# Layer 1 of a four-layer graph network: two of a group's four additions placed ahead of VectorE's wait for the edge weights

## The chip, the cores and the metric

One core of a Trainium2 chip runs the whole program. The metric is the device time of one execution in microseconds; lower is better.

## The reference

Four message-passing layers follow each other on 3125 nodes with 160 features (64 scalars and 32 vectors of three components) and 100000 edges. Before each layer the rows are normalised. The change lies in layer 1, which computes per edge a set of 224 weights from 64 edge scalars, multiplies them with the features of the source node, and sums the products at the destination node:

```python
h = jnp.maximum(_layernorm(x, axis=-1), 0.0)
hid = jax.nn.silu(edge_scalars @ fc_w1 * _inv(R))
w = hid @ fc_w2 * _inv(FC_HID)
w1, w2, w3, w4, w5 = jnp.split(w, [64, 128, 160, 192], axis=-1)
es = h_s[edge_src]
ev = h_v[edge_src]
m_s1 = w1 * es * e0
m_s2 = w4 * jnp.einsum('eci,ei->ec', ev, e1) * _inv(3)
m_v1 = (w2 * es)[:, :, None] * e1[:, None, :]
m_v2 = w3[:, :, None] * ev * e0[:, :, None]
m_v3 = w5[:, :, None] * jnp.cross(ev, e1[:, None, :]) * _inv(2)
agg_s = jax.ops.segment_sum(mid_s, edge_dst, num_segments=n) * inv_nn
agg_v = jax.ops.segment_sum(mid_v, edge_dst, num_segments=n) * inv_nn
```

The other three layers gather, sum and mix in a similar way, without weights per edge.

## The kernel before

Edges are sorted into slots of 128, one tile each, so that a tile holds edges of one block of 25 destination nodes. Four tiles are a group; layer 1 has 228 groups. Nine groups (`TURN`) and the work on one tile of 125 nodes make one turn of a hardware loop; there are 25 node tiles, and three groups run ahead of the first turn. Each engine has its own written-out program (`block.gpsimd`, `block.scalar`, `block.tensor`, `block.vector`), and semaphores join them. Nothing is scheduled: the order of the code is the order on the engine.

In layer 1 a group n goes through these steps.

- GpSimd gathers the 128 source rows of each of its four tiles from DRAM with one indirect DMA each (L614, `gather`) into one of three slots of `rows_x`. It first waits until VectorE has freed the slot (`slot_free`).
- TensorE turns the edge scalars (L1079, `turn_wide`), ScalarE copies them (L798), TensorE makes the hidden layer (L1090), ScalarE applies Silu (L809), and TensorE multiplies with the second matrix into PSUM banks 4 and 5 (L1101), which raises `w_ready`. These weights have one buffer: L1101 waits for `msg_ready` of the group before.
- VectorE (`edges_of` in `block.vector`) waits for the gathered rows and writes the one-hot of the destinations, times the four edge attributes (`make_hot`: L1320, L1323). An empty instruction (L1463) frees the slot of the group before. Then it waits for `w_ready` and forms the products of weights and rows: L1469, L1472 and five calls of `weigh` (L1455). The last raises `msg_ready`.
- TensorE scatters: the one-hot times the products goes to PSUM, tiles 0 and 1 to bank 0 (`scatter(n, s, 0)`), tiles 2 and 3 to bank 1 (L935, L936, L939), two groups later than the weights. Each bank's scatter waits for the additions that have emptied it (`added`).
- VectorE adds the four results to the running sums in SBUF (`add(n, at, t)`, L1303, t = 0 to 3). An even t waits for the bank's scatter (`scattered`), and each waits for the addition before it.

So in iteration n TensorE does: scatter n-2 bank 0, hidden layer n, scatter n-2 bank 1, weights n, transposes n+1. VectorE does: one-hot n, products of n, with the four additions of n-2 between them.

The node tile of a turn is turned by TensorE behind groups 1 and 2 of it (L953 to L958, L963) and mixed with the layer's matrices behind group 3 (L971, L972, L915, L916); at group 5 VectorE adds the new rows and takes their statistics (L1489 to L1337).

Of the kernel before, what the change touches and what calls it, by code (L numbers as in the profile page):

```python
# [61 lines left out]
def program(nc, a, out):  # L62
    with ExitStack() as ctx:
# [98 lines left out]
        def repeat(ap, dim, n):  # L162

            shape = list(ap.shape)
            shape[dim] = n
            return ap.broadcast_to(shape)

        def three(ap):

            return ap.rearrange("p (c n) -> p c n", n=V)  # L170
# [112 lines left out]
        def bank(n, lo=0, hi=BANK, rows=P):  # L283
            return psum[0:rows, n * BANK + lo:n * BANK + hi]
# [97 lines left out]
        def wait_for(eng, s, n):  # L382

            if not (isinstance(n, int) and n <= 0):
                eng.wait_ge(s, n)
# [30 lines left out]
        def group_at(i, g):  # L416

            return i * TURN + (AHEAD + g), g % SLOTS, i * (TURN // SLOTS) + (1 + g // SLOTS + 1)
# [714 lines left out]
        def _(dve):  # L1133
# [138 lines left out]
            for layer in range(4):  # L1272
# [17 lines left out]
                def places(first, n):  # L1290
                    _, at = nc.values_load_multi_w_load_instructions(
                        where_to[:, bass.ds(first * GROUP, n * GROUP)], engines=[mybir.EngineType.DVE],
                        min_val=0, max_val=(BLOCKS - 1) * F,
                        skip_runtime_bounds_check_because="made on the chip as min(block, BLOCKS - 1) * F with block a count")
                    return [at[k:k + GROUP] for k in range(0, n * GROUP, GROUP)]

                def add(n, at, t):

                    if t % 2 == 0:
                        dve.wait_ge(scattered, n * 2 + (2 * groups + t // 2 + 1))  # L1300
                    wait_for(dve, added, n * 4 + (4 * groups + t))
                    blk_sums = sums[0:high, bass.ds(at[t], F)]
                    tt(blk_sums, blk_sums, bank(t // 2, F * (t % 2), F * (t % 2) + F, high), ALU.add).then_inc(added, 1)  # L1303

                def add_all(n, at, s):
                    for t in range(GROUP):
                        add(n, at, t)
                        if t == 2 and layer != 1:

                            dve.engine_nop().then_inc(slot_free[s], 1)  # L1310

                def make_hot(i, g):
                    n, s, times = group_at(i, g)
                    dve.wait_ge(x_ready[s], times * 64 + 64 * THIRDS * layer)
                    third = (1 + g // SLOTS) % SLOTS
                    r = rec[:, third, s * GROUP:(s + 1) * GROUP, :]
                    hs = hot[:, s, :, 0:high].rearrange("p t (k n) -> p t k n", k=kinds)

                    eq = hs[:, :, 4, :] if kinds == 5 else one_hot[:, s, :, 0:wide]
                    tt(eq, repeat(r[:, :, 1:2], 2, wide),  # L1320
                       repeat(iota_row[:, 0:wide].rearrange("p (o n) -> p o n", o=1), 1, GROUP), ALU.is_equal).then_inc(eq_ready, 1)
                    dve.wait_ge(eq_ready, n + (groups + 1))
                    tt(hs[:, :, 0:4, :], repeat(eq.rearrange("p t (o n) -> p t o n", o=1), 2, 4),  # L1323
                       repeat(r[:, :, 2:6].rearrange("p t (k o) -> p t k o", o=1), 3, wide), ALU.mult).then_inc(hot_ready, 1)
# [105 lines left out]
                elif layer == 3:  # L1430

                    dve.wait_ge(n_rows, ranks)

                    def turn(i, edges, cur, prev):
                        for g in range(TURN):
                            if edges:
                                n, s, _ = group_at(i, g)
                                if s == 0:
                                    at = places(n - 1, SLOTS)
                                make_hot(i, g)  # L1440
                                add_all(n - 1, at[s], (s - 1) % SLOTS)
                            elif cur and g == 0:
                                add_all(GROUPS - 1, places(GROUPS - 1, 1)[0], (GROUPS - 1) % SLOTS)
                            if cur and g == 6:
                                dve.wait_ge(n_gated, i + NTILES)
                                tt(fin[0:NT, 0:F], st_h[0:NT, :], relu[0:NT, :], ALU.add).then_inc(n_fin, 1)

                                wait_for(dve, stored, i * 16 - 16)
                                dve.wait_ge(n_fin, i + 4 * NTILES)
                                tt(x_new[0:NT, :], fin[0:NT, 0:F], st_x[0:NT, :], ALU.add).then_inc(n_new, 1)  # L1450
                else:
                    wps = psum[:, 4 * BANK:6 * BANK].rearrange("p (t c) -> p t c", t=GROUP)

                    def weigh(o, rows, lo, n):
                        return tt(o, rows, repeat(wps[:, :, lo:lo + V].rearrange("p t (o n) -> p t o n", o=1), 2, n), ALU.mult)  # L1455

                    def edges_of(i, g, at):

                        n, s, _ = group_at(i, g)
                        make_hot(i, g)  # L1460
                        if not (isinstance(n, int) and n == 0):

                            dve.engine_nop().then_inc(slot_free[(s - 1) % SLOTS], 1)  # L1463
                        dve.wait_ge(w_ready, n + 1)
                        r = rows_x[:, s, :, :]
                        m = msg[:, s, :, :]
                        rv = r[:, :, S:F].rearrange("p t (c n) -> p t c n", n=V)
                        pieces = m[:, :, S + F:MSG].rearrange("p t (q n) -> p t q n", n=V)
                        tt(m[:, :, 0:S], r[:, :, 0:S], wps[:, :, 0:S], ALU.mult)  # L1469
                        if at:  # L1470
                            add(n - 2, at, 0)
                        tt(m[:, :, F:F + S], r[:, :, 0:S], wps[:, :, S:2 * S], ALU.mult)  # L1472
                        if at:
                            add(n - 2, at, 1)
                        weigh(m[:, :, S:F].rearrange("p t (c n) -> p t c n", n=V), rv, 128, 3)
                        if at:
                            add(n - 2, at, 2)
                            add(n - 2, at, 3)
                        weigh(pieces[:, :, 0:1, :], rv[:, :, 0:1, :], 160, 1)
                        weigh(pieces[:, :, 4:6, :], rv[:, :, 1:3, :], 160, 2)  # L1480
                        weigh(pieces[:, :, 1:3, :], rv[:, :, 1:3, :], 192, 2)
                        weigh(pieces[:, :, 3:4, :], rv[:, :, 0:1, :], 192, 1).then_inc(msg_ready, 1)

                    def turn(i, edges, cur, last):
                        for g in range(TURN):
                            if cur and g == 5:
                                dve.wait_ge(n_gated, i)
                                vecs = three(fin[0:NT, 96:192])
                                stt(vecs, repeat(gate[0:NT, S:96].rearrange("p (o n) -> p o n", o=1), 1, 3), 1.0, vecs, ALU.add, ALU.mult  # L1489
                                    ).then_inc(n_scaled, 1)  # L1490

                                dve.wait_ge(n_rows, i + (ranks - 1))
                                tt(x_new[0:NT, 0:S], st_x[0:NT, 0:S], gate[0:NT, 0:S], ALU.add)
                                dve.wait_ge(n_scaled, i)
                                tt(x_new[0:NT, S:F], st_x[0:NT, S:F], fin[0:NT, 96:192], ALU.add).then_inc(n_new, 1)
                                new_stats(i + ranks)
                            if edges:
                                n, s, _ = group_at(i, g)
                                if s == 0:
                                    at = places(n - 2, SLOTS)  # L1500
                                edges_of(i, g, at[s])
                            elif g == 0:

                                at = places(GROUPS - 2, 2)
                                for k in range(2):
                                    add_all(GROUPS - 2 + k, at[k], None)
                                dve.engine_nop().then_inc(slot_free[(GROUPS - 1) % SLOTS], 1)
# [5 lines left out]
                else:  # L1513
                    at = places(0, 2)
# [49 lines left out]
```

## Time and profile before

| what | value |
|---|---|
| time, median of 3 runs | 8011.08 us (7988.36 to 8039.31) |
| the profiled execution | 7991.15 us, span of the core 7989.4 us |
| TensorE, VectorE, GpSimd busy | 62%, 61%, 65% of the span |
| layer 1 | about 3700 to 5105 us of the span |

The busy shares are means over stages that differ: layer 1 alone has TensorE busy for 1229.88 of 1400 us. The profile names for each engine what ended its idle time; a row of the form "A <- B" says that A was released by B.

### The profile page before, as it was taken

Reading aid. Unit: us, or ns where it says so; the run is one execution under the profiler, and the core shown is the slowest. Engines: PE = TensorE matmul, PEld = TensorE weight load, DVE = VectorE, ACT = ScalarE, POOL = GpSimd, SP = SyncE. Lnnn points to the kernel's source line nnn. Section 1 sums busy time; section 2 is a strip of 40 time slices with the busy share of each in tenths; the row PEclk is TensorE's granted clock in tenths of the full one; section 3 lists DMA queues with packets and bytes.
Section 4 is the critical chain, followed back from the end, with each engine's and each line's share of the span. In section 5 each row is a group of like instructions: output and inputs, shape, how many; then the busy total and the mean of one; then the engine's idle time right before and its main releaser. Section 6 shows DMA issues by size and latency. Waiting matters only on the chain.

```text
span 7989.4 us, 100502 instructions
## 1 busy us (share of the span) xinstructions
PE 4958.0 (62%) x26618; PEld 3150.2 (39%) x26618; DVE 4905.9 (61%) x10772; ACT 1031.9 (13%) x3078; POOL 5232.5 (65%) x5570
## 2 busy tenths in 40 slices
PE   6447440255555455566888888676777766666665
PEld 1001000233334333344555555455555544444444
DVE  8999992155545455566777777467777776444443
ACT  0000000000110001011333333211111111001100
POOL 0778776777777777756666666465555553777775
PEclk9555555566666666678999999677777776555655
DMA  6000001222222222243333333522222224333335
GB/s 203 4 4 2 4 4 19 57 58 60 61 62 59 58 63 60 61 53 67 80 78 81 79 78 78 56 56 49 49 51 50 51 50 43 94 94 93 94 94 62
DMA packets 522656, 483.22 MB, mean 60 GB/s; under 512 B 350752, under 2 KB 429918, under 8 KB 520670
## 3 DMA queue, kind: packets, MB, share of 16 engines
q0 software_dynamic: 225280, 329.68, 20.4%
q1 hardware_dynamic: 284310, 144.74, 7.4%
q10 hardware_dynamic: 13000, 8.00, 0.3%
q8 instruction: 31, 0.51, 0.0%
q14 instruction: 35, 0.29, 0.0%
HBM read 405.94 MB, written 76.11 MB: 60 GB/s over the span
## 4 chain that ended last, share of the span: by engine, by line
POOL 25%; PE 22%; issue 19%; DMA 16%; DVE 14%; DVEq 2%; SPq 0%; POOLq 0%; ACT 0%; another core or an unknown queue 0%; ACTq 0%
POOL common L614 10%; POOL slots_src L583 8%; POOL slots_dst L583 7%; DMA late<-slots_dst 5%; DVE sums L1303 5%; DVE late L1373 3%; DMA late<-in_attrs 3%; DMA common<-table,late 3%; PE psum L936 3%; PE psum L935 3%; PE psum L1101 2%; PE psum L942 2%; DMA common<-table,common 2%; DMA common<-slots_src 2%; PE psum L996 2%
## 5 line engine op out<-in xcount | busy, mean ns | idle before, releaser
L942 PE MATMUL psum<-common 128*125 128x160 f32 (+1 forms) x5472 | 1466.1, 431 | 2212.9 <-DVE sums L1303 1918.6
L614 POOL DMA_INDIRECT common<-table,common x1824 | 1781.2, 977 | 1051.9 <-issue 520.1
L614 POOL DMA_INDIRECT common<-table,late x1824 | 1746.8, 958 | 933.2 <-issue 495.7
L942 PEld LDWEIGHTS psum<-common 128*125 128x125 f32 (+1 forms) x5472 | 1192.2, 267 | 2548.2 <-DVE sums L1303 2018.1
L1303 DVE TENSOR_TENSOR sums<-sums,psum 125x160 f32 (+2 forms) x3648 | 1160.6, 318 | 415.6 <-PE psum L942 104.8
L583 POOL DMA_INDIRECT slots_src<-late x784 | 880.0, 1122 | 275.1 <-issue 230.9
L583 POOL DMA_INDIRECT slots_dst<-late x784 | 760.3, 970 | 266.2 <-issue 215.7
L1320 DVE TENSOR_TENSOR common<-common,iota_row 128x100 f32<-128x100 f32 x456 | 119.0, 261 | 1166.2 <-DMA common<-table,common 1133.0
L907 PE MATMUL psum<-sums,upto_b 128*128 128x504 bf16 x392 | 235.2, 600 | 494.1 <-DVE sums L1228 494.1
L1320 DVE TENSOR_TENSOR late<-late,iota_row 128x128 f32<-128x128 f32 (+1 forms) x456 | 127.2, 279 | 668.9 <-DMA common<-table,late 660.1
L1164 DVE TENSOR_TENSOR sums<-sums,iota_row 128x504 bf16<-128x504 f32 x784 | 497.1, 673 | 0.2
L935 PE MATMUL psum<-late,common 128*96 128x64 f32 x1824 | 336.8, 267 | 171.2 <-DVE sums L1303 166.0
L936 PE MATMUL psum<-late,common 128*32 128x160 f32 x1824 | 428.2, 317 | 0.0
L935 PEld LDWEIGHTS psum<-late,common 128*96 128x96 f32 x1824 | 247.2, 165 | 357.7 <-DVE sums L1303 217.9
L1455 DVE TENSOR_TENSOR late<-common,psum 128x128 f32<-128x128 f32 (+2 forms) x1140 | 383.7, 386 | 0.0
L907 PEld LDWEIGHTS psum<-sums,upto_b 128*128 128x128 bf16 x392 | 40.8, 104 | 789.0 <-DVE sums L1228 789.0
L1373 DVE TENSOR_TENSOR late<-psum,late 125x1536 f32<-125x1536 f32 x200 | 341.5, 1749 | 3.5 <-PE psum L987 2.8
L939 PE MATMUL psum<-late,common 128*32 128x96 f32 x5472 | 339.8, 262 | 0.0
L1385 DVE TENSOR_REDUCE late<-late 125x48 f32<-125x3072 f32 x100 | 335.3, 3353 | 3.4
L972 PE MATMUL psum<-mix,common 32*125 32x160 f32 (+1 forms) x900 | 328.6, 455 | 0.0
L1367 DVE TENSOR_TENSOR late<-psum,late 125x1024 f32<-125x1024 f32 x200 | 239.3, 1217 | 140.7 <-PE psum L996 140.7
L971 PE MATMUL psum<-mix,common 128*125 128x160 f32 (+1 forms) x900 | 320.9, 450 | 2.8 <-ACT common L708 2.8
(221 smaller groups left out, 7565.9 us busy)
## 6 DMA issues: line engine op xcount, KB each, us to landing
late<-slots_dst SPq DMA_DIRECT2D x152, 420.0 KB, 3.4
slots_dst<-late SPq DMA_DIRECT2D x1, 32025.0 KB, 92.7
common<-table,common POOLq DMA_INDIRECT x1824
common<-table,late POOLq DMA_INDIRECT x1824
late<-in_attrs SPq DMA_DIRECT2D x49, 544.0 KB, 5.0
slots_src<-late POOLq DMA_INDIRECT x784
slots_dst<-late POOLq DMA_INDIRECT x784
common<-slots_src SPq DMA_DIRECT2D x152, 36.0 KB
```

Of the source, the lines that this page charges most:

```text
L583: pool.indirect_dma_start(out=slots, out_offset=bass.IndirectOffsetOnAxis(ap=to[:, s, j:j + 1], axis=0), in_=stage[:, s, j, :], in_offset= ...
L614: pool.indirect_dma_start(out=rows_x[:, s, t, :], out_offset=None, in_=table[layer], in_offset=bass.IndirectOffsetOnAxis(ap=rec[:, third, ...
L935: mm(o[0:96, 0:S], hs[:, V:P], m[:, F:F + S], start=opens, stop=False, skip_group_check=True)
L936: mm(o[96:P, :], hs[:, 0:V], m[:, 0:F], start=opens, stop=True, skip_group_check=True)
L939: last = mm(three(o[c * V:c * V + V, S:F]), hs[:, V + c * V:2 * V + c * V], piece, start=False, stop=True, skip_group_check=True)
L942: last = mm(o[0:high, :], hot[:, s, t, 0:high], rows_x[:, s, t, :], start=opens, stop=True, skip_group_check=True)
L972: last = mm(o[:, 0:cols], g_hi[:, at], mix_at(layer, k, P, V, 0, cols), start=False, stop=(k == kinds - 1), skip_group_check=True)
L1164: tt(in_b[:, s], repeat(blk.rearrange("p (q c) -> p q c", q=4)[:, :, bass.ds(quad, 1)], 2, BUCKETS), repeat(iota_row[:, 0:BUCKETS].rearran ...
L1303: tt(blk_sums, blk_sums, bank(t // 2, F * (t % 2), F * (t % 2) + F, high), ALU.add).then_inc(added, 1)
L1373: last = tt(prod[0:NT, :].rearrange("p (m w d u) -> p m w d u", m=3, d=2, u=V)[:, :, :, d, :], repeat(part_of[c][:, d * BANK:d * BANK + BA ...
L1385: reduce(b_red[0:NT, S:F].rearrange("p (m w) -> p m w", m=3)[:, :, (c - 4) * 16:(c - 3) * 16], prod[0:NT, :].rearrange("p (m w u) -> p m w ...
L1455: return tt(o, rows, repeat(wps[:, :, lo:lo + V].rearrange("p t (o n) -> p t o n", o=1), 2, n), ALU.mult)
```

## The change

Additions 0 and 1 of group n-2 move from behind the first and the second product of group n to a place ahead of the wait for the weights of group n. Additions 2 and 3 stay behind the third product.

```diff
                             dve.engine_nop().then_inc(slot_free[(s - 1) % SLOTS], 1)
+                        if at:
+
+                            add(n - 2, at, 0)
+                            add(n - 2, at, 1)
                         dve.wait_ge(w_ready, n + 1)
...
                         tt(m[:, :, 0:S], r[:, :, 0:S], wps[:, :, 0:S], ALU.mult)
-                        if at:
-                            add(n - 2, at, 0)
                         tt(m[:, :, F:F + S], r[:, :, 0:S], wps[:, :, S:2 * S], ALU.mult)
-                        if at:
-                            add(n - 2, at, 1)
                         weigh(m[:, :, S:F].rearrange("p t (c n) -> p t c n", n=V), rv, 128, 3)
```

On VectorE, from the instruction that frees a slot to the third product of the same group (`sums` are the running sums, `late` holds the products, `common` the gathered rows; L1469 and L1472 are L1473 and L1474 after the change):

```order
 L1463 ISA
-L1469 TENSOR_TENSOR late<-common,psum 128x4x64 [waits w_ready]
-L1303 ISA [waits added,scattered]
-L1303 TENSOR_TENSOR sums<-sums,psum 128x160
-L1472 TENSOR_TENSOR late<-common,psum 128x4x64
-L1303 ISA [waits added]
-L1303 TENSOR_TENSOR sums<-sums,psum 128x160
+L1303 ISA [waits added,scattered]
+L1303 TENSOR_TENSOR sums<-sums,psum 128x160
+L1303 ISA [waits added]
+L1303 TENSOR_TENSOR sums<-sums,psum 128x160
+L1473 TENSOR_TENSOR late<-common,psum 128x4x64 [waits w_ready]
+L1474 TENSOR_TENSOR late<-common,psum 128x4x64
```

Both additions now stand between the one-hot and the wait for the weights, side by side.

TensorE's order is the same before and after. From the transposes of one iteration to the weights it reads:

```order
L1079 MATMUL psum<-ident,late 128x128 x2
L935 MATMUL psum<-late,common 96x64 [waits added]
L936 MATMUL psum<-late,common 32x160
L939 MATMUL psum<-late,common 32x96 x3
L935 MATMUL psum<-late,common 96x64
L936 MATMUL psum<-late,common 32x160
L939 MATMUL psum<-late,common 32x96 x3
L1089 ISA [waits es_copied]
L1090 MATMUL psum<-late,small 128x256
L935 MATMUL psum<-late,common 96x64 [waits added]
```

The first L935 waits for addition 1 of the group before (its bank 0), the last for addition 3 (bank 1).

## Rows read from the trace of the kernel before

**Rows 1.** Who waited for whom, 3700 to 5105 us: us in total, times, longest.

```profile
DVE late L1469 <- PE psum L1101: 343.2, 200, 9.8
PE psum L935 <- DVE sums L1303: 166.0, 178, 3.3
DVE late L1320 <- DMA common<-table,late: 26.0, 19, 4.0
```

**Rows 2.** Two stretches: length, busy us of each engine, granted clock, DMA share, GB/s.

```profile
4346.14:4400.72 54.58, 48.13 (x502) 29.85 (x500) 39.21 (x126) 17.94 (x50) 34.77 (x36) 1.00 0.32 79
...
5001.15:5055.74 54.59, 44.14 (x403) 26.57 (x398) 32.21 (x105) 15.38 (x42) 28.91 (x31) 0.80 0.91 66
```

**Rows 3.** VectorE in a plain group, in order of time: start, us, what.

```profile
4306.30 0.42 DVE L1469 TENSOR_TENSOR late<-common,psum 128x256 f32<-128x256 f32 x1 [1.26 <-PE psum L1101]
4306.63 0.31 DVE L1303 TENSOR_TENSOR sums<-sums,psum 128x160 f32 x1
...
4307.20 0.31 DVE L1303 TENSOR_TENSOR sums<-sums,psum 128x160 f32 x1
...
4307.43 0.55 DVE L1455 TENSOR_TENSOR late<-common,psum 128x384 f32<-128x384 f32 x1
...
4307.89 0.76 DVE L1303 TENSOR_TENSOR sums<-sums,psum 128x160 f32 x2
...
4308.57 1.14 DVE L1455 TENSOR_TENSOR late<-common,psum 128x128 f32<-128x128 f32 x4
...
4309.63 0.28 DVE L1320 TENSOR_TENSOR late<-late,iota_row 128x128 f32<-128x128 f32 x1
...
4309.95 0.69 DVE L1323 TENSOR_TENSOR common<-late 128x512 f32<-128x512 f32 x1
...
4311.90 0.42 DVE L1469 TENSOR_TENSOR late<-common,psum 128x256 f32<-128x256 f32 x1 [1.26 <-PE psum L1101]
```

**Rows 4.** TensorE in the same group, and at L935 behind the high transpositions.

```profile
4306.18 0.44 PE L1079 MATMUL psum<-ident,late 128*128 128x128 f32 x2
...
4307.56 0.38 PE L935 MATMUL psum<-late,common 128*96 128x64 f32 x2 [0.95 <-DVE sums L1303]
...
4309.50 0.30 PE L935 MATMUL psum<-late,common 128*96 128x64 f32 x2
...
4310.82 1.03 PE L1101 MATMUL psum<-small,late 64*128 64x224 f32 x8
...
4329.98 0.38 PE L935 MATMUL psum<-late,common 128*96 128x64 f32 x2 [0.51 <-DVE sums L1303]
```

**Rows 5.** GpSimd's gathers by line, 3700 to 5105 us: busy, mean ns, idle before.

```profile
L614 POOL DMA_INDIRECT common<-table,late x904 | 868.2, 960 | 524.2 <-DVEq L1463 263.1 <-issue 244.0 <-DMA late<-slots_dst 17.1
```

**Rows 6.** Gathers behind a mixing in order of time, and VectorE's wait for one.

```profile
4350.58 0.94 POOL L614 DMA_INDIRECT common<-table,late  x1 [6.35 <-DVEq L1463]
4353.68 1.25 POOL L614 DMA_INDIRECT common<-table,late  x1 [2.16 <-issue]
...
4361.50 0.95 POOL L614 DMA_INDIRECT common<-table,late  x1 [0.30 <-issue]
...
4364.59 0.29 DVE L1320 TENSOR_TENSOR late<-late,iota_row 128x128 f32<-128x128 f32 x1 [0.28 <-DMA common<-table,late]
...
4365.26 1.17 POOL L614 DMA_INDIRECT common<-table,late  x1 [0.30 <-issue]
```

**Rows 7.** VectorE's first product in the three groups around a mixing.

```profile
4334.32 0.42 DVE L1469 TENSOR_TENSOR late<-common,psum 128x256 f32<-128x256 f32 x1 [1.25 <-PE psum L1101]
...
4343.89 0.42 DVE L1469 TENSOR_TENSOR late<-common,psum 128x256 f32<-128x256 f32 x1 [5.19 <-PE psum L1101]
...
4349.68 0.42 DVE L1469 TENSOR_TENSOR late<-common,psum 128x256 f32<-128x256 f32 x1
```

**Rows 8.** The chain that ended last, at the start of layer 1.

```profile
3703.31 1.87 PE psum L1101 x8
```

## The prediction

> **What bounds the kernel now.** The page puts the edge work of layer 1 (lines 1469, 1455, 1101, 935) between 3700 and 5105 us. I read first who waited for whom there [rows 1]: VectorE stood 343.2 us before L1469 until TensorE had made the weights (200 of 228 groups), and TensorE stood 166.0 us before its first scatter matmul L935 until VectorE's additions L1303 had landed (178 times). Two engines that wait for each other form a loop, so the next view is the stretches of one turn, nine groups and one node tile [rows 2]: the 21 turns between 3801 and 4947 us take 54.58 us each, as the one shown, with TensorE busy 48.1 us at full clock; only what follows, where the DMA share is 0.91 instead of 0.32, looks different.
>
> One plain group lasts 5.60 us [rows 3], from one L1469 (4306.30) to the next (4311.90). Its loop: the weights come; VectorE runs product, addition 0, product, addition 1, which ends at 4307.20 + 0.31 = 4307.51; TensorE, whose transposes L1079 began at 4306.18 and which then had nothing it was allowed to do, starts the scatter of bank 0 at 4307.56 [rows 4]; from there it is continuous work (bank 0, hidden layer, bank 1 at 4309.50, weights at 4310.82) until VectorE's next product at 4311.90: 4.34 us. So 1.26 + 4.34 = 5.60, and the two products and two additions before L935 are on the path. At the other end VectorE has idled 1.26 us [rows 3].
>
> **The change, part by part.** Nothing is added or removed: per group the same instructions, no DMA, no queue but VectorE's. (a) The two additions stand behind the one-hot work and the empty instruction that frees a slot, so GpSimd's release isn't delayed by them. What they wait for (the scatter of bank 0 of group n-2) ended before 4309.50, while they now begin near 4310.6: no new wait. (b) TensorE's scatter of bank 0 no longer waits. How soon L935 can follow the transposes is an estimate: the eight matmuls of L1101 take 1.03 us, 0.13 each, so two transposes hold TensorE for some 0.27 us, not the 4307.56 - 4306.18 = 1.38 of now. That is 1.11 us less (the row's own idle, counted from a modelled end, gives 0.95 as the lower bound), a TensorE cycle of **4.49 us**. The second scatter waits for addition 3; without the moved pair that ends 1.9 us after the weights (starts 0.33, 0.34 and 0.46 apart, then 0.76), and TensorE, whose transposes start 0.12 ahead of VectorE's product, gets to it at -0.12 + 0.27 + 1.94 = 2.1 (1.94 from 4307.56 to 4309.50). It holds by 0.2 us. (c) VectorE: interleaved, the block from L1469 to L1455 takes 1.13 us, of which a product takes 0.33 and an addition 0.23 from start to start. Two additions side by side take 0.68 (4307.89 to 4308.57), since the second waits for the first. VectorE's own cycle is now 5.60 - 1.26 - 0.08 (an overlap that the idle time hid) = 4.26, and becomes 4.26 - 0.45 + 0.68 = **4.49 us**.
>
> For the start of an addition the Trainium skill has another rule: "VectorE: DVE Perf Modes", section "The DRAIN you can't avoid", says that an operation starts only when the pipe has emptied and that a semaphore between two costs nothing extra. By that the pair would cost as much side by side as interleaved, and (c) would be 4.26. The trace disagrees: starts lie 0.33 us apart behind a product of 0.42 us and the pair needs 0.68 against 0.46 [rows 3].
>
> (d) What is late next is the **gather**. GpSimd issues four per group, each 0.96 us busy [rows 5] with 0.30 us between: (868.2 + 244.0 + 17.1)/904 = 1.249 us each (the 17.1 us are gaps put down to the records), so **5.0 us per group**, more than either engine. Its spare time now is the 263.1 us in which it waited for a slot [rows 5], mostly once a turn: the mixing of a node tile holds TensorE, the slots are full, and the gathers restart late (6.35 us of idle, [rows 6]). A gather that starts while VectorE writes the one-hot (L1323, both inputs in SBUF) is longer: 1.17 us at 4365.26 against 0.95 [rows 6], with L1323 from 4364.91 (0.32 behind L1320) to 4365.60. Back to back gathers meet that more often, so I take 5.1 us where gathers rule.
>
> The Trainium skill has this as a lock: "SBUF — State Buffer", section "Who interferes with whom", says that a VectorE operation with two SBUF inputs and a GpSimd operation that reads SBUF exclude each other. The 1.17 us agrees; the rule by itself would let every fourth gather lose up to the 0.69 us of L1323.
>
> **The sum, over one turn.** I count from the weights of the group ahead of the mixing, 4334.32 = 0 [rows 7]. Mixing: the next weights come at 9.57, before and after; TensorE never waited in it. Then comes the group with the new node rows' statistics, in which VectorE is never idle: before it ended at 15.36; now 15.36 - 0.45 + 0.68 = 15.6, 0.2 later. TensorE's scatter starts behind addition 1 at about 15.7, so the next weights are at 15.7 + 4.34 = 20.1. The first gather behind the pause started at 16.26 [rows 6] and is released 0.45 earlier, 15.8; the fourth starts at 19.6, and its data are seen some 3 us behind that (4361.50 to 4364.59), at 22.6; VectorE wants them at 20.1 + 3.33 - 0.45 = 23.0. So the next weights are used at 20.1 + 4.49 = 24.6; from there gathers rule, with data at 27.7, 32.8 and 37.9, and 4.49 - 2.88 = 1.6 us for the one-hot and the pair: 29.3, 34.4, 39.5. The group with the low transpositions, which never waited, has at most the 0.2 us of TensorE that hid behind addition 1: about 5.4, 44.9. The one with the high transpositions was 5.6 with 0.51 idle [rows 4]: 5.0 now, 49.9. The turn is **49.9 instead of 54.58, 4.7 us less**. In 7 of the 21 turns, each third one, the second of these gathers has 2.16 us of idle ahead of it (4353.68, [rows 6]); today the slots hide that, then it pushes what follows by some 1.8: such turns give 3.0.
>
> 14 x 4.7 + 7 x 3.0 = 87 us. Ahead of the first node tile 14 plain groups go from 5.6 to 5.1: 7 us. Four groups behind the last undisturbed turn give 2; behind them the DMA share is 0.91 and GpSimd gets only 31 of 36 gathers into the same time [rows 2]: the data are the limit, and nothing is won. Layers 0, 2 and 3 don't change. **96 us in all.** The profiled execution took 7991.15 us: 7895. The median of the three runs shown, 8011.08, lies 20 us above it, and I forecast against the median with part of that: **7912 us**. About 1% (80 us) is what a measurement of this kernel can tell from no change; the forecast is just beyond.
>
> **Rivals.** First, *TensorE's wait goes whole*: if gathers kept ahead, a turn would be 9.57 + 5.4 + 5.0 + 6 x 4.49 = 46.9, 7.7 less, 21 times, and 14 x 1.11 at the start: 177 us, about 7830. GpSimd's 36 x 1.249 = 45.0 us of issue in a turn would just allow it, but it stands still with full slots in the mixing, some 5 us even then, and 45 + 5 is more than 46.9.
>
> Second, *gathers grow dearer*: if every group loses 0.3 us to the one-hot writes, or the 2.16 us pause comes every turn, a turn saves 2 to 3 us: 45 to 65 us, near 7960. For it: the 1.17 us and the pause stand in the trace. Against: GpSimd's mean is 0.96, and 0.95 the plain value.
>
> Third, *slower through TensorE's clock*. In this stretch 2.4 GHz is granted throughout (1.00 in [rows 2]), but the first groups of the layer ran partly at 1.2 GHz, where the eight matmuls of L1101 take 1.87 us [rows 8] instead of 1.03 (the last row of [rows 2] has a mean of 0.80). If the new rhythm, in which both engines wait for data together, lets the clock fall, TensorE's 4.34 us become 4.34 x 1.82 = 7.9 and a group at least 8.1 instead of 5.1. It decides from a share of 96/(228 x 3.0) = 14% of the groups; at 30% the kernel would be near 8110. Against it: the pauses of TensorE get shorter, 0.6 us in a plain group for 1.1, and the longest by this sum is 1.7 us, behind the mixing.
>
> Fourth, *it does nothing*: the additions would still be waited for, or the loop lie elsewhere. The 166.0 us of TensorE behind L1303 speak against it.
>
> **How the numbers follow.** Forecast (gain 70 to 125): 0.62. Dearer gathers: 0.20. Whole gain: 0.08. Slower by the clock: 0.05. Nothing: 0.05. The range leaves out the clock, half of nothing and the far end of the whole gain: 7850 to 7985. Faster by over 1%: most of the forecast and the whole gain, 0.60; within 1%: the smaller gains, 0.34; slower 0.06.
>
> **What would show it.** In the changed profile the idle before L935 behind L1303 falls from 166 to below 60 us, remaining mainly in the group behind the mixing; VectorE's wait for the weights falls from 343 to below 160; its wait at L1320 for gathers grows from 26 us to over 60; GpSimd's wait for L1463 falls by at least 80; turns are 49 to 52 us, in two lengths; the mixing's 9.57 stays. The prediction is wrong if plain groups stay at 5.6 (another releaser of L935), if they reach 4.5 (gathers weren't the limit), or if the granted clock leaves 1.00 before 4850 us.

## The result, and the profile after

The changed kernel takes **7941.81 us** (median of 4, 7926.0 to 7955.07) where the kernel before takes 8009.89: ratio 0.991, interval 0.9885 to 0.9935, 68 us. Beside the kernel before on another chip the ratio was 0.9901 (0.9872 to 0.9929). The direction and the range (7850 to 7985) held. The forecast of 7912 had 96 us between two profiled executions, and those differ by 36 (7991.15 and 7955.07). The ratio lies just inside 1%, where the prediction put 0.34; it had put 0.60 on more.

Who waited for whom in layer 1, 3700 to 5105 us, in the changed kernel (columns as in [rows 1]; the first product is L1473 now):

```profile
POOL common L614 <- DVEq L1463: 241.4, 122, 12.3
DVE late L1473 <- PE psum L1101: 146.9, 108, 7.0
DVE sums L1303 <- PE psum L939: 90.8, 27, 6.7
```

From 3650 us on, with one wait of 13.3 us at the very start that [rows 1] leave out:

```profile
DVE late L1320 <- DMA common<-table,late: 69.8, 61, 13.3
PE psum L935 <- DVE sums L1303: 53.6, 62, 4.9
```

TensorE's wait for the additions went from 166.0 to 53.6 us, VectorE's for the weights from 343.2 to 146.9. The 90.8 us of VectorE behind L939 are new in this place: once a turn addition 0 waits for a scatter that stands behind the mixing. Before the change VectorE idled in the same stretch at its first product, until the weights came ([rows 7], 5.19 us). It costs nothing, as the weights come later still.

VectorE in a plain group of the changed kernel:

```profile
4603.60 0.41 DVE L1473 TENSOR_TENSOR late<-common,psum 128x256 f32<-128x256 f32 x1
4603.93 0.42 DVE L1474 TENSOR_TENSOR late<-common,psum 128x256 f32<-128x256 f32 x1
4604.26 0.55 DVE L1455 TENSOR_TENSOR late<-common,psum 128x384 f32<-128x384 f32 x1
...
4606.79 0.69 DVE L1323 TENSOR_TENSOR common<-late 128x512 f32<-128x512 f32 x1
4607.41 0.77 DVE L1303 TENSOR_TENSOR sums<-sums,psum 128x160 f32 x2
4608.09 0.41 DVE L1473 TENSOR_TENSOR late<-common,psum 128x256 f32<-128x256 f32 x1
```

The pair of additions takes 0.68 us from start to start and VectorE's cycle is 4.49 us, both as worked out. TensorE around the same two groups:

```profile
4603.74 0.38 PE L935 MATMUL psum<-late,common 128*96 128x64 f32 x2 [0.33 <-DVE sums L1303]
...
4607.96 0.44 PE L1079 MATMUL psum<-ident,late 128*128 128x128 f32 x2
4608.23 0.38 PE L935 MATMUL psum<-late,common 128*96 128x64 f32 x2
```

Where nothing holds it, L935 starts 0.27 us behind L1079 (1.38 before). Now the turns. Three of the changed kernel, and all 21 together (columns as in [rows 2]; the granted clock is the third from the end):

```profile
3838.75:3890.89 52.14, 49.92 (x502) 31.28 (x501) 39.95 (x126) 18.06 (x51) 34.92 (x36) 0.93 0.34 84
3890.89:3952.98 62.09, 60.16 (x489) 36.64 (x489) 40.06 (x127) 17.30 (x49) 34.37 (x36) 0.72 0.29 70
4590.88:4640.68 49.80, 47.27 (x502) 29.66 (x501) 39.79 (x127) 18.15 (x51) 34.43 (x36) 1.00 0.34 87
3789.28:4909.68 1120.40, 1073.66 (x10514) 666.96 (x10513) 839.07 (x2626) 379.50 (x1052) 725.70 (x756) 0.91 0.32 81
```

At full clock a turn takes 49.80 us, against 54.58. But the mean clock of the 21 turns is 0.91. Read in steps of 1 us, the granted clock fell in 14 of them, which took 52.1 to 62.1 us; the seven in which it stayed at 1.00 took 49.5 to 51.5. The same stretch of the kernel before:

```profile
3801.28:4947.64 1146.36, 1010.95 (x10503) 626.74 (x10501) 821.35 (x2626) 375.39 (x1050) 727.73 (x756) 1.00 0.32 79
```

The turns differ by 26.0 us in these two executions. The gain in the span, 7989.4 - 7953.3 = 36.1, is these 26.0, 12.0 ahead of the first node tile (5.3 of which lie before the layer's first product, at 3705.2 and 3699.9), 1.6 in the last turns, and -3.5 behind them.

Where does the clock fall? First TensorE in the pause that follows the group with the statistics, some 10 us behind a mixing; then the stretches around it and around another fall:

```profile
3840.19 0.44 PE L1079 MATMUL psum<-ident,late 128*128 128x128 f32 x2
3842.04 0.38 PE L935 MATMUL psum<-late,common 128*96 128x64 f32 x2 [1.41 <-DVE sums L1303]
...
3844.35 0.47 PE L935 MATMUL psum<-late,common 128*96 128x64 f32 x2
...
3846.61 1.86 PE L1101 MATMUL psum<-small,late 64*128 64x224 f32 x8
```

```profile
3842.00:3843.00 1.00, 0.96 (x12) 0.65 (x12) 1.00 (x3) 0.97 (x3) 0.89 (x1) 1.00 0.00 0
3843.00:3844.00 1.00, 1.00 (x12) 0.63 (x11) 0.87 (x5) 1.00 (x1) 0.05 (x1) 0.79 0.34 72
3844.00:3850.00 6.00, 6.00 (x43) 3.48 (x41) 3.86 (x11) 2.67 (x8) 3.84 (x4) 0.50 0.47 129
...
3932.00:3937.00 5.00, 5.00 (x62) 3.32 (x58) 4.24 (x13) 1.43 (x4) 3.92 (x4) 1.00 0.33 64
3937.00:3942.00 5.00, 5.00 (x24) 2.79 (x20) 3.76 (x12) 0.68 (x2) 3.78 (x5) 1.00 0.50 144
3942.00:3943.00 1.00, 1.00 (x5) 0.68 (x4) 0.00 (x0) 0.00 (x0) 0.70 (x2) 0.79 0.56 97
3943.00:3948.00 5.00, 5.00 (x41) 2.68 (x40) 0.64 (x2) 1.00 (x4) 3.25 (x4) 0.50 0.27 64
```

There are two kinds. At 3843 the clock falls from 2.4 to 1.2 GHz (granted clock 1.00 to 0.50) behind a pause of 1.41 us. At 3942 it falls without a pause: TensorE was busy throughout, but with the mixing, 24 matmul records in 5 us where the groups have 62. L1101 then takes 1.86 us for 1.03. Of the 17 falls in the 21 turns, 8 follow such a pause within 2 us and 9 lie 4 to 5 us into the mixing; there is no third kind.

### The profile page after: what moved, and what is told of

It is laid out like the page before. It is cut to its first block, busy times and chain, and to the rows that moved or that the text cites. A ratio compares the mean times of both kernels' runs of the same rounds, so it can differ in the third digit from the quotient of the medians.

```text
span 7953.3 us, 100502 instructions
## 1 busy us (share of the span) xinstructions
PE 5041.7 (63%) x26618; PEld 3208.2 (40%) x26618; DVE 4928.6 (62%) x10772; ACT 1035.6 (13%) x3078; POOL 5222.6 (66%) x5570
## 4 chain that ended last, share of the span: by engine, by line
POOL 25%; PE 20%; DMA 18%; issue 18%; DVE 15%; DVEq 2%; ACT 1%; SPq 0%; POOLq 0%; ACTq 0%; another core or an unknown queue 0%
POOL common L614 9%; POOL slots_src L583 8%; POOL slots_dst L583 7%; DMA late<-slots_dst 6%; DVE sums L1303 4%; DMA common<-table,late 4%; DVE late L1373 3%; DMA late<-in_attrs 3%; PE psum L942 3%; DMA common<-table,common 2%; PE psum L996 2%; PE psum L972 2%; PE psum L1101 2%; PE psum L936 2%; PE psum L971 2%
## 5 line engine op out<-in xcount | busy, mean ns | idle before, releaser
L1320 DVE TENSOR_TENSOR common<-common,iota_row 128x100 f32<-128x100 f32 x456 | 119.3, 262 | 1152.2 <-DMA common<-table,common 1118.7
L1320 DVE TENSOR_TENSOR late<-late,iota_row 128x128 f32<-128x128 f32 (+1 forms) x456 | 126.4, 277 | 695.8 <-DMA common<-table,late 689.2
L936 PE MATMUL psum<-late,common 128*32 128x160 f32 x1824 | 458.0, 336 | 0.0
L935 PE MATMUL psum<-late,common 128*96 128x64 f32 x1824 | 350.8, 278 | 57.1 <-DVE sums L1303 53.6
L935 PEld LDWEIGHTS psum<-late,common 128*96 128x96 f32 x1824 | 265.8, 179 | 238.8 <-issue 131.7
L907 PEld LDWEIGHTS psum<-sums,upto_b 128*128 128x128 bf16 x392 | 40.9, 104 | 789.4 <-DVE sums L1228 789.4
L939 PE MATMUL psum<-late,common 128*32 128x96 f32 x5472 | 358.6, 275 | 0.0
```

Of the source, the lines that this page charges most:

```text
L935: mm(o[0:96, 0:S], hs[:, V:P], m[:, F:F + S], start=opens, stop=False, skip_group_check=True)
L936: mm(o[96:P, :], hs[:, 0:V], m[:, 0:F], start=opens, stop=True, skip_group_check=True)
L939: last = mm(three(o[c * V:c * V + V, S:F]), hs[:, V + c * V:2 * V + c * V], piece, start=False, stop=True, skip_group_check=True)
```

## The experiments

There were two theories. **Clock**: the loop gained what was forecast, and part is lost in stretches at 1.2 GHz that begin in the mixing or behind it. **Gathers** (or VectorE's longer own cycle): the missing part is in dearer plain groups. Each ratio is to the kernel before on the same chip, whose medians were 7971.41 (the first four runs), 7993.0 (the next four) and 8004.18 us (the last four). "Turns" are the 21 between the first and the twenty-second node tile, read from one profiled execution.

| run | median us | ratio to before (interval) | turns: shortest, mean, longest us | mean clock in the turns |
|---|---|---|---|---|
| nomix_before | 7896.56 | 0.9913 (0.9868 to 0.9957) | 50.6, 51.0, 52.2 | 0.99 |
| nomix_after | 7820.89 | 0.9796 (0.9742 to 0.9851) | 45.7, 47.3, 52.4 | 0.96 |
| fill_after | 7900.63 | 0.9917 (0.9887 to 0.9948) | 49.8, 51.7, 55.3 | 0.97 |
| fill_before | 8176.57 | 1.0236 (1.0172 to 1.0299) | 56.4, 64.0, 75.6 | 0.84 |
| one_moved | 8053.97 | 1.0076 (1.0037 to 1.0116) | 53.0, 58.3, 72.2 | 0.88 |
| ahead_of_hot | 7921.92 | 0.9878 (0.9821 to 0.9936) | 49.6, 52.3, 56.2 | 0.94 |
| three_gathers | 7861.21 | 0.9823 (0.9758 to 0.9888) | 49.3, 51.7, 55.2 | 0.94 |
| split_mixing | 7852.87 | 0.9785 (0.972 to 0.985) | 48.2, 48.7, 49.5 | 1.00 |
| split_before | 7963.75 | 0.9933 (0.9911 to 0.9954) | 53.2, 53.3, 56.0 | 1.00 |
| split_and_ahead | 7867.99 | 0.9818 (0.9796 to 0.9839) | 48.4, 49.5, 53.6 | 0.99 |
| after_again | 7927.25 | 0.9901 (0.9872 to 0.9929) | 49.8, 51.7, 55.3 | 0.95 |
| before_again | 8001.33 | 1.0011 (0.9979 to 1.0044) | 54.6, 54.6, 54.7 | 1.00 |

**Without most of the mixing**, of the changed kernel and of the kernel before.

```diff
-                    for k in range(kinds):
+                    for k in range(1 if layer == 1 else kinds):
...
-                    if layer == 1:
-                        last = linear(o[:, 0:cols], h_t, *own_rows(layer), False)
```

> The changed kernel with most of layer 1's mixing left out: of the five pairs of matmuls behind group 3 (four kinds and the node's own rows) only the first is done, so the output is not the reference's. Theory (clock): the part of the gain that is missing, some 30 us in the mean run and 60 us in the profiled one, went into stretches at 1.2 GHz that TensorE enters during the mixing and in the pause behind it. Without the mixing the granted clock stays at 1.00 from 3800 to 4850 us, a turn takes 9 x 5.0 to 5.1 us and a little for the statistics, 46 to 47 us, and the time is 95 to 110 us below that of the unchanged kernel with the same cut. Rival (dearer gathers or a dearer VectorE take the missing part): the turn is 48 us or more at full clock, and the distance to the unchanged kernel with the same cut stays near the 68 us of the full kernels.

> The kernel before with the same cut of the mixing (output not the reference's). Both theories: TensorE's cut work was on its path, 4 x 1.04 = 4.2 us less per turn, 50.4 us instead of 54.58, 24 times: about 100 us below the kernel before, 7910 us, at a clock of 1.00 in the turns.

The cut turn of the kernel before came near what was worked out, 50.7 us for 50.4. In the changed one the shortest is 45.7, so the change is worth 5.0 at full clock. But the clock still fell (0.96), the mean turn was 47.3, and the two medians lie 75.7 us apart (70 without the one execution of nomix_before at 7971.27), which is what the rival expected, not the 95 to 110 of the theory. The rival's mechanism falls all the same, as it wanted turns of 48 us or more at full clock. nomix_before itself came 75 us below the kernel before, not 100. The clock theory is half right: the granted clock fell 11 times in the turns of nomix_after, each time within about 2 us behind the pause of 1.4 to 1.5 us and never in what is left of the mixing. The kernel before with the same cut, whose pause is 1.1 to 1.3 us, lost the clock in 4 of its 21 turns, always behind that pause, so a turn of 50.7 us doesn't always keep it.

**The pause filled**, in the changed kernel.

```diff
+                            if cur and edges and g == 5:
+                                for _ in range(10):
+                                    mm(bank(6, 0, P), ident[:, :], ident[:, :], start=True, stop=True, skip_group_check=True)
```

> The changed kernel with ten matmuls of 128 columns (0.13 us each) on data that nobody uses, placed where TensorE pauses 1.4 us behind group 5 of each turn until VectorE's additions land. Theory (clock, started by the pause): the stretches at 1.2 GHz that begin behind this pause disappear, those that begin in the mixing stay, and the time falls by 10 to 40 us below the changed kernel, to 7900 to 7930. Second theory (the mixing alone starts them): unchanged, 7942 within 15 us. Rival (gathers): unchanged too, and the clock has no part in it.

Each float matmul appears twice in the trace, so the fill is some 2.2 us long and covers the pause whole. Where the clock falls came as the theory said: no fall behind a pause is left in the 21 turns (8 in the changed kernel), and all 6 lie in the mixing. So the mixing in one piece is enough to start a fall, without any pause of 1 us or more. The profiled execution has a mean clock of 0.97 instead of 0.91, and turns of 51.7 us on average for 53.4. But the second trace of the changed kernel also has 51.7, and the ratios (0.9917 here, 0.991 and 0.9901 there) don't tell the fill from no change. The fill wasn't shown to save time.

**The kernel before with a longer turn.**

```diff
                     pe.wait_ge(n_high, i + ranks)
+                    if layer == 1:
+                        for _ in range(8):
+                            mm(bank(6, 0, P), ident[:, :], ident[:, :], start=True, stop=True, skip_group_check=True)
```

> The kernel before with eight matmuls of 128 columns (about 1.0 us, nobody uses the result) ahead of the mixing of layer 1. Theory (a turn of 54.58 us happened to keep the full clock, any other length may lose it): turns get 1.0 us longer at full clock, 25 us in all, and stretches at 1.2 GHz appear between 3800 and 4850 us, so that the time is more than 40 us above the kernel before. Rival (only the changed rhythm, with its longer pause behind the mixing, lets the clock fall): the granted clock stays 1.00, turns are 55.6 us, the time is 25 us above, 8035.

Matmuls that lengthen the turn by 1.8 us (56.4 at full clock for 54.58) cost 205 us, 8.5 per turn. The added work itself explains 24 x 1.8 = 44 of them; the rest is the clock. Only 4 of the 21 turns kept the full clock. One turn of it:

```profile
3875.40:3946.70 71.30, 65.83 (x514) 39.09 (x512) 39.15 (x127) 17.96 (x50) 34.53 (x36) 0.71 0.24 61
```

Thus the moved additions are not needed for the clock to fall: this kernel has its additions and its pauses where they were. That the length of the turn does it isn't shown by this run alone. The added matmuls stand directly ahead of the mixing and so also lengthen the piece without the groups' many small matmuls, in which 15 of its 18 falls lie; the same work placed elsewhere in the turn wasn't run. What is shown of the 54.58 us is that both traces of the kernel before keep the clock: before_again has 21 turns of 54.6 and 54.7 us at 1.00 once more.

> The kernel before once more, for a second trace. Clock theory: its turns are 54.6 us at a clock of 1.00 again, in most or all of the 21; where single executions of it are slow, as some were by 50 us, turns of more than 55 us would appear. Rival (its constant clock in the first trace was chance): a mix of turns from 54.6 to 70 us.

**One addition moved**, the other behind the second product.

```diff
                         if at:

                             add(n - 2, at, 0)
-                            add(n - 2, at, 1)
                         dve.wait_ge(w_ready, n + 1)
...
                         tt(m[:, :, F:F + S], r[:, :, 0:S], wps[:, :, S:2 * S], ALU.mult)
+                        if at:
+                            add(n - 2, at, 1)
```

> Half of the change: only addition 0 stands ahead of the wait for the weights, addition 1 behind the second product. VectorE then releases TensorE 0.33 + 0.33 + 0.31 + 0.05 = 1.0 us after the weights instead of 1.26: 5.37 us per plain group, and a turn of 53.0 us at full clock, 1.6 less. By the loop alone the gain is 21 x 1.6 + 14 x 0.23 = 37 us. Theory (clock: the 54.58 us turn kept 2.4 GHz, other lengths lose some of it): turns of 53 us stand beside turns of 55 to 65, and the time is no better than the kernel before, 0 to 80 us above it. Rival (the clock only falls through the longer pause behind the mixing, which is shorter here): all turns 53.0 us, 37 us below before.

The shortest turns are 53.0 us to the tenth, as the loop says. In the first six the clock stays at 0.97 or above; then comes one of 68 us, and behind it turns of 56.1 us with one of 72 every third to fifth. The seventh turn:

```profile
4118.59:4186.58 67.99, 64.23 (x499) 37.30 (x497) 39.25 (x127) 17.94 (x50) 33.99 (x36) 0.69 0.25 64
```

The kernel is slower than before by 0.4 to 1.2%: a step that shortens every plain group lost 61 us on the median. Its mixing and its pause of 1.14 us behind the statistics are those of the kernel before. So these two, which kept the full clock in turns of 54.58 us, lose it in shorter turns: 3 falls follow that pause and 9 lie in the mixing.

**The additions further ahead.** In `edges_of` they come ahead of `make_hot`, and in group 5 ahead of the statistics.

```diff
+                        if at and not early:
+                            add(n - 2, at, 0)
+                            add(n - 2, at, 1)
                         make_hot(i, g)
...
+                            if cur and edges and g == 5:
+                                n, s, _ = group_at(i, g)
+                                add(n - 2, at[s], 0)
+                                add(n - 2, at[s], 1)
                             if cur and g == 5:
                                 dve.wait_ge(n_gated, i)
```

> The changed kernel with the two additions moved further, ahead of the one-hot of their group, and ahead of the statistics in the group that has them. TensorE's pause of 1.4 us behind the mixing goes, since addition 1 lands before the statistics; VectorE's work is the same, slots are released 0.68 us later, so a turn at full clock stays at 49.8 to 50.6 us. Theory (the pause starts part of the slow stretches): fewer stretches at 1.2 GHz, 10 to 40 us below the changed kernel. Rival (the mixing alone starts them, at any length of a turn): as the changed kernel within 15 us, or up to 20 us above it through the later release.

Turns of 49.6 to 56.2 us and a ratio of 0.9878 (0.9821 to 0.9936): the same as the changed kernel. The pause of 1.4 us ahead of the first scatter behind the statistics is gone, but not the pause: somewhat later TensorE waits for the additions ahead of another scatter, 0.91 us in some turns and 1.36 us in 12 of the 21, as here:

```profile
4221.19 0.38 PE L935 MATMUL psum<-late,common 128*96 128x64 f32 x2 [0.91 <-DVE sums L1303]
...
4538.70 0.38 PE L935 MATMUL psum<-late,common 128*96 128x64 f32 x2 [1.36 <-DVE sums L1303]
```

The clock still falls, 0.94 in the mean: 3 times behind a pause of 1.36 us, 11 times in the mixing. So this run didn't do what it was meant to, remove the pause; that a fall needs no pause is shown by fill_after.

**Three gathers instead of four** in layer 1 (`for t in range(3 if layer == 1 else GROUP)`, with VectorE's wait lowered accordingly).

> The changed kernel with three instead of four gathers per group in layer 1 (a quarter of the source rows is left out, so the output is not the reference's). The step of the prediction that gathers rule plain groups: GpSimd needs 3.75 us per group, VectorE's and TensorE's 4.49 us rule instead, the intervals of 4.98 to 5.01 us between first products go, and a turn at full clock takes 48.4 us, 1.4 less, 3 less where the 2.16 us pause was; VectorE's wait at L1320 for gathers goes to under 20 us before 4850 us. The last two turns, where data come late, get shorter too, by 15 to 40 us. In all 50 to 90 us below the changed kernel. Rival (gathers never ruled, VectorE's own work does): turns stay at 49.8, only the last two get shorter.

The usual turn at full clock went from 49.8 to 49.3, where 48.4 was expected, though GpSimd now waited 477.4 us for slots (3700 to 5105 us; 241.4 in the changed kernel). The 80 us in the median lie in the expected 50 to 90, but only some 51 us are shown for the reasons given. The two traces are 116.7 us apart: 43.9 ahead of the first node tile, of which 40.9 lie before the layer's first product; 35.5 in the 21 turns, by estimate 18 through shorter turns (1053.5 at full clock to 21 x 49.3) and 17 through the clock; and 32.9 in the last three turns (150.8 us instead of 183.7). The first products in one turn at full clock show what rules:

```profile
4111.37 0.41 DVE L1473 TENSOR_TENSOR late<-common,psum 128x256 f32<-128x256 f32 x1
4115.95 0.41 DVE L1473 TENSOR_TENSOR late<-common,psum 128x256 f32<-128x256 f32 x1
4120.44 0.41 DVE L1473 TENSOR_TENSOR late<-common,psum 128x256 f32<-128x256 f32 x1
4124.94 0.41 DVE L1473 TENSOR_TENSOR late<-common,psum 128x256 f32<-128x256 f32 x1
4129.91 0.41 DVE L1473 TENSOR_TENSOR late<-common,psum 128x256 f32<-128x256 f32 x1
4134.92 0.42 DVE L1473 TENSOR_TENSOR late<-common,psum 128x256 f32<-128x256 f32 x1 [0.44 <-PE psum L1101]
```

4.58, 4.49 and 4.50 us are VectorE's own cycle; 4.97 and 5.01 stay without the fourth gather. In the changed kernel the same places read 4.59, 4.98, 4.49, 4.98, 5.01. So gathers rule one interval of a turn, the second, by half a microsecond. The first of the two that stay has 0.39 us ahead of L1320 put down to issue, in a group in which VectorE loads the addresses of the next sums (L1291); the second has TensorE waiting 0.47 us for ScalarE's Silu (L809), which stands behind the staging of a node tile.

**The mixing in two parts**, on the changed kernel and on the kernel before, and with the additions further ahead.

```diff
-                    for k in range(kinds):
+                    for k in {None: range(kinds), 0: (0, 1), 1: (2, 3)}[part]:
...
+                    if part == 0:
+                        return
...
-                                mixing(i)
+                                mixing(i, 0)
+                            if cur and g == 4:
+                                mixing(i, 1)
```

> The changed kernel with the mixing of layer 1 in two parts: kinds 0 and 1 behind group 3, kinds 2 and 3 and the node's own rows behind group 4; VectorE then waits about 1 us for the gates ahead of the statistics. At full clock TensorE's 46.9 us and GpSimd's 45 us lie closer together, the slots are not all full in the mixing, and a turn takes 48.5 to 50.5 us. Theory (5 us of mixing in one piece start slow stretches): they get rarer, 10 to 40 us below the changed kernel. Rival (any phase does): as the changed kernel within 20 us.

> The kernel before with the mixing in the two parts of the run split_mixing, the additions where they were. It tells what of that run's gain is the split and what the moved additions. Theory (the additions are worth 1.1 us per plain group as long as the clock stays up): the split alone leaves the plain groups at 5.60 us, a turn at 53 to 54.5 us, and the time near the kernel before, 0 to 30 us below it; split_mixing is then 110 to 140 us faster than this one. Rival (the split is what gained): this kernel is already 60 us or more below the kernel before, turns 51 us or less.

> Both further steps together: the mixing in two parts, the two additions ahead of the one-hot and of the statistics. At full clock the clock theory sees little left to win: turns of 48 to 49 us at 1.00 as in split_mixing, the same time within 15 us. Rival: the slots released 0.68 us later hold the gathers back, now that slots are rarely full, and it is 10 to 25 us slower than split_mixing.

All turns of split_mixing together, and two turns and all of split_before:

```profile
3791.83:4810.00 1018.17, 979.82 (x10472) 619.09 (x10473) 839.37 (x2616) 376.39 (x1047) 727.70 (x752) 1.00 0.35 89
```

```profile
3801.64:3854.84 53.20, 47.87 (x502) 29.82 (x501) 39.38 (x125) 17.84 (x51) 34.52 (x36) 1.00 0.34 83
4120.86:4176.82 55.96, 50.87 (x502) 31.23 (x501) 39.34 (x125) 17.85 (x51) 34.46 (x36) 0.94 0.31 77
3801.64:4921.60 1119.96, 1008.30 (x10501) 627.53 (x10501) 825.88 (x2625) 374.90 (x1051) 727.38 (x756) 1.00 0.32 81
```

With the mixing in two parts the clock stays at 1.00 in all 21 turns of split_mixing and in 20 of split_before (once it fell, 0.8 us behind the second part, a turn of 56.0 us). The moved additions then give what the loop promised: 53.2 to 48.5 us per turn, 4.7 us. The medians stand at 0.9785 and 0.9933 of the kernel before, 0.985 of each other, some 118 us; the two ratios come from two chips. The changed kernel with the split, **7852.87 us, is the fastest of those that compute the whole reference**: 140 us below the kernel before on its chip. Beside ahead_of_hot on the same chip it gains 69 us, more than the 10 to 40 expected. Moving the additions further ahead on top wasn't shown to give anything (7867.99, on another chip; the ratios' intervals overlap), and in its trace the clock fell 3 times, once behind a pause of 1.56 us: the split doesn't always keep it.

The split changes one thing more. TensorE's pauses of 1.0 us or more in the 21 turns (16 in the changed kernel, 21 in the kernel before) are gone, none in split_mixing and none in split_before. So both places in which the clock fell went with one edit, and these runs don't tell which of the two counts. For the changed kernel fill_after and nomix_after bear on it: without the pauses 6 falls stay, without the long mixing 11, and only the run without both has none.

**The changed kernel again.**

> The changed kernel once more, for a second trace and more times beside the kernel before. Clock theory: the stretches at 1.2 GHz lie in other turns than in the first trace, most again from within the mixing or behind the pause that follows it; turns of 49.5 to 50 us are again the shortest; ratio to before 0.985 to 0.995.

Turns of 49.8 to 55.3 us in another order than in the first trace, 1084.6 us in all 21 against 1120.4 there. It has 13 falls, 3 in the mixing and 10 behind a pause, where the first trace had 9 and 8. The pattern isn't fixed, and its cost differs by 36 us between two executions of the same code.

## Why the prediction was right, and where its size was off

The range held although one of the mechanisms that it left out came true. By two of its own signs the prediction was wrong: the granted clock left 1.00 before 4850 us, and some plain groups reached 4.5 us (4.49 and 4.59 between first products). That the time still fell within the range is in part luck: the clock's loss was 67 and 31 us in the two traces of the changed kernel, and fill_before shows that it can be some 160 (205 less 44). Term by term:

- *TensorE and VectorE release each other in a loop, with two products and two additions in it*: right. TensorE 4.49 us per group, the pair at 0.68, the 0.27 us behind the transposes, 53.0 us for half the step.
- *A turn of 49.9 us*: right at full clock, 49.8, in part because two errors cancel (next point); the weights behind the group with the statistics are used 6.03 us after its own (15.6 - 9.57 in the sum), and the mixing stays at 9.57. Turns with the 2.16 us pause take 50.8 to 50.9, a gain of 3.7 where 3.0 stood.
- *Gathers are late next, 5.1 us for four groups of a turn*: wrong in size. They rule one interval, by 0.5 us; three_gathers shows it. The sum came out right because two other waits of 0.4 to 0.5 us, for addresses and for ScalarE, stand where the gathers were put. VectorE's wait at L1320 grew from 26 to about 56 us, less than the 60 named, and GpSimd's for slots fell by 22, not by 80. The gathers lengthened by one-hot writes hardly came: in the turn of 49.80 us 34 of 36 took 0.94 to 0.96 us.
- *Without late gathers a turn would take 46.9 us* (first rival): its sum counts the group with the statistics as a plain one of 4.49 us instead of 6.03, so it is 1.5 us too short; 48.4 was the value to expect.
- *An addition's start*: the trace gives the 0.68 us of a pair side by side. The 0.33 us behind a product of 0.42 us doesn't contradict the section that the prediction cites, though. The Trainium skill, "VectorE: DVE Perf Modes", section "The DRAIN you can't avoid", adds that a following operation that isn't held starts earlier.
- *Turns at 49 to 52 us in two lengths*: wrong, 49.5 to 62.1.
- *The clock stays at 2.4 GHz*: this is the term that was mis-sized. The sum put its cost at zero and the third rival gave it a chance of a twentieth. With 14 turns of 49.8 and 7 of 50.9 the 21 turns would take 1053.5 us; the first trace has 67 us more, the second 31. 96 less these leaves 29 and 65, and the times lie near there: 36 us in the span of the first trace, 68 in the median. The rival's argument against itself, that pauses get shorter, holds for plain groups alone. The pause behind the statistics got longer, as the sum itself had it (1.7 us; measured 1.41, after 1.13), and 8 of the 17 falls stand behind it. The other 9 came in work without a pause, which the argument didn't reckon with.

What stays open is the condition itself: what lets the clock fall in one turn and not in the next. With the whole mixing in one piece, turns of 54.58 us kept the clock (42 of 42 in two traces), and kernels whose turns at full clock are 49.8, 53.0 or 56.4 us lost it in 7 to 17 of 21. With the mixing in two parts, turns of 53.2 us kept it in 20 of 21 and turns of 48.5 in all. The nearest pair is 53.0 in one piece against 53.2 in two parts, and it speaks for the split. But the split also took away the pauses, and it changes the length. That the length by itself decides is a guess that fits these runs: a split turn of another length, or a longer turn with neither mixing nor pauses touched, wasn't run.

## What to carry to other kernels

When two engines release each other, write out the loop instruction by instruction from one period of the timeline, then the cycle of every other engine; that gave the turn to 0.1 us. Check the granted clock where a change alters a period, even if it is 1.00 throughout: a constant clock in an exactly repeating loop may not outlast a small change, and a few matmuls added to the kernel before show that in one run. Here it paid to cut a long piece of few, large matmuls up among the others, which also took TensorE's longest pauses away.

## What the runs showed of the hardware

- TensorE's clock fell to 1.2 GHz while TensorE was busy by the profile for all of the 10 us before (3932 to 3942), in a stretch with 24 matmul records in 5 us after 62 in 5 us. Pauses of 0.95 us in every plain group and of 1.13 to 1.22 us once a turn were followed by no fall in the 42 turns of the kernel before in two traces; the same 1.14 us were followed by one 3 times in one_moved and 3 times in fill_before.
- Turns without a fall took 49.5 to 51.5 us in the changed kernel, turns with one 52.1 to 62.1. In one_moved it was 53.0 to 53.8 and 54.5 to 72.2.
- Eight float matmuls of 128 columns ahead of the mixing lengthened the turn by 1.8 us, 0.23 each, nearly twice the 0.13 us expected. Each of them leaves two records in the trace, a transposition of the same size one.
- Every third turn, in all these kernels with four gathers, one gather has 2.16 us of idle ahead of it with no releaser (4353.68 in [rows 6]; 1.85 in two turns of nomix_after), that is once in 108 gathers. With three gathers per group no such gap stands between 3800 and 4760 us.
- The new rows of the first node tile of layer 1 came between 3745 and 3819 us in the fourteen traces, whose programs are the same up to layer 1. The layer's first product came between 3655.7 and 3718.0 us, so 62 us of this spread arose in identical code ahead of it, and the first groups of the layer took 86.5 to 103.5 us. Why it differs isn't known; it is as large as the gain, and only several executions average it out.
